# Storing the list of targets between the loads of x, and the list of sources behind them

### What is the reference?

```python
h = _layernorm(x)                                  # x: 6250 x 256
z = jnp.einsum('nd,hdf->nhf', h, W)                # 4 heads of 64
es = jnp.einsum('nhf,hf->nh', z, att[:, :64])
ed = jnp.einsum('nhf,hf->nh', z, att[:, 64:])
e = leaky_relu(es[src] + ed[dst], 0.01)            # one score per edge
alpha = softmax of e over the edges of each target dst
x = x + segment_sum(alpha * z[src], dst)
x = x + experts(_layernorm(x))
```

### Which lines change?

The target list is loaded first as before, but it is stored between the second and the third load of x; the source list is loaded and stored behind all loads of x. Each list has a semaphore of its own: GpSimd's first gathers wait for the target list's store, the gathers of the visits' rows for the source list's too. GpSimd's memset of `clear` waits until the search's comparison and the `steps_up` behind it are done.

```diff
-        ids_out = sem("ids_out")
+        ids_out = [sem(f"ids_out{k}") for k in range(2)]
...
             sp.wait_ge(blank, 2)
-            for k, (to, edges) in enumerate(((srcI, src), (dstI, dst))[::-1]):
+            def load_edges(k):
+                to, edges = ((srcI, src), (dstI, dst))[k]
                 for p0, p1 in ((0, RFULL // 16 * 16), (RFULL // 16 * 16, RFULL)):
-                    sp.dma_start(to[p0:p1, :], edges[p0 * RE:p1 * RE].rearrange("(p t) -> p t", t=RE)).then_inc(edges_in[1 - k], 16)
-                sp.dma_start(to[RFULL:RUNS, 0:RTAIL], edges[RFULL * RE:EDGES].rearrange("(p t) -> p t", t=RTAIL)).then_inc(edges_in[1 - k], 16)
+                    sp.dma_start(to[p0:p1, :], edges[p0 * RE:p1 * RE].rearrange("(p t) -> p t", t=RE)).then_inc(edges_in[k], 16)
+                sp.dma_start(to[RFULL:RUNS, 0:RTAIL], edges[RFULL * RE:EDGES].rearrange("(p t) -> p t", t=RTAIL)).then_inc(edges_in[k], 16)
+            def store_edges(k):
+                sp.wait_ge(edges_in[k], 48)
+                sp.dma_start(ids[k, :].rearrange("(r e) -> r e", r=RUNS), (srcI, dstI)[k][:, :]).then_inc(ids_out[k], 16)
+            load_edges(1)
...
                 sp.dma_start(X[:, c * C:c * C + full, :],
                              x[c * C * P:(c * C + full) * P, :].rearrange("(t p) d -> p t d", p=P)).then_inc(x_in[c], 16)
+                if c == 1:
+                    store_edges(1)
             sp.dma_start(X[0:TAIL, NT - 1, :], x[(NT - 1) * P:NODES, :]).then_inc(x_in[-1], 16)
-            for k, of in ((1, dstI), (0, srcI)):
-                sp.wait_ge(edges_in[k], 48)
-                sp.dma_start(ids[k, :].rearrange("(r e) -> r e", r=RUNS), of[:, :]).then_inc(ids_out, 16)
+            load_edges(0)
+            store_edges(0)
             sp.wait_ge(made, 7)
...
+            pool.wait_ge(look, K["steps_at"])
             pool.memset(clear[:, :], 0.0).then_inc(made, 1)
-            pool.wait_ge(ids_out, 32)
+            pool.wait_ge(ids_out[1], 16)
             for part in range(2):
                 pool.wait_ge(look, K["tiles_at"][part])
...
             pool.wait_ge(planned, 1)
+            pool.wait_ge(ids_out[0], 16)
             for k in (1, 0):
```

### What does the profiler show before the change?

One profiled execution on the slowest core, in us unless ns is written; L12 is line 12 of the kernel. 1 busy time (PEld: TensorE's weight loads), 2 busy tenths in 40 slices (PEclk: granted clock), 3 DMA queues, 4 the chain that ended last, 5 costly groups with the idle time before them and its releaser, 6 DMA issues. The chain is left out here.

```text
span 2112.2 us, 38581 instructions
## 1 busy us (share of the span) xinstructions
PE 1510.0 (71%) x8406; PEld 1110.0 (53%) x8407; DVE 1340.3 (63%) x3350; ACT 1042.0 (49%) x3606; POOL 1321.3 (63%) x1207
## 2 busy tenths in 40 slices
PE   6810256666766677676666564847999999999998
PEld 6600133443434344344334342215888888888887
DVE  7612556766766676676666678854666666666665
ACT  1500267677667767757556644531333333333333
POOL 4776777777777777777777742301455556555555
PEclk9955577767767776777777776765999999999999
DMA  6412456556555655644444421538122232222231
GB/s 231 147 41 74 149 164 170 151 159 172 160 154 165 175 151 159 172 113 111 110 114 110 110 72 36 171 47 351 30 47 45 45 49 46 45 44 46 46 48 24
DMA packets 144258, 235.15 MB, mean 111 GB/s; under 512 B 36177, under 2 KB 105049, under 8 KB 141722
## 3 DMA queue, kind: packets, MB, share of 16 engines
q0 software_dynamic: 65248, 143.26, 28.7%
q1 hardware_dynamic: 78906, 90.95, 12.9%
HBM read 179.62 MB, written 56.35 MB: 112 GB/s over the span
## 5 line engine op out<-in xcount | busy, mean ns | idle before, releaser
L990 POOL DMA_INDIRECT z<-zt,srcV x832 | 801.3, 963 | 263.9 <-issue 179.5
L1083 PE MATMUL ups<-z,hot 128*128 128x260 f32 x1664 | 631.6, 532 | 205.5 <-ACT z L1008 157.5
L1008 ACT ACTIVATE z<-z 128x64 f32<-128x64 f32 x2496 | 606.6, 332 | 5.3 <-ACT z L1020 4.8
L1083 PEld LDWEIGHTS ups<-z,hot 128*128 128x128 f32 x1664 | 397.0, 260 | 401.4 <-DVE acc L887 227.5
L887 DVE TENSOR_TENSOR acc<-ups,acc 128x260 f32 x832 | 349.6, 420 | 240.3 <-PE ups L1083 221.8
L1612 POOL DMA_INDIRECT out_dram<-y,dest x112 | 232.7, 2078 | 243.1 <-ACT y L1713 218.2
L1648 PE MATMUL hps<-exT,w 128*128 128x256 f16 x2736 | 310.3, 274 | 6.8 <-issue 5.5
L1659 PE MATMUL yps<-w,hparts 128*128 x2688 | 302.6, 273 | 0.0
L1648 PEld LDWEIGHTS hps<-exT,w 128*128 x2736 | 267.1, 98 | 43.2 <-issue 11.0
L1659 PEld LDWEIGHTS yps<-w,hparts 128*128 128x128 f16 x2688 | 262.8, 98 | 30.0
L1701 ACT ACTIVATE h<-hps,b1T 128x256 f32<-128x256 f32 x456 | 185.1, 472 | 61.7 <-PE hps L1648 45.9
(11 more groups left out here) (323 smaller groups left out, 1510.2 us busy)
## 6 DMA issues: line engine op xcount, KB each, us to landing
wraw<-in_L_ffn_W_dram SPq DMA_DIRECT2D x64, 256.0 KB, 4.1
wsplit<-wparts SPq DMA_DIRECT2D x64, 256.0 KB, 3.2
w<-wsplit SPq DMA_DIRECT2D x16, 1024.0 KB, 22.0
z<-zt,srcV POOLq DMA_INDIRECT x832
xnd<-xnorm SPq DMA_DIRECT2D x7, 896.0 KB, 4.9
x<-in_x_dram SPq DMA_DIRECT2D x6, 896.0 KB, 10.0
out_dram<-x SPq DMA_DIRECT2D x6, 896.0 KB
zt<-zsb SPq DMA_DIRECT2D x7, 520.0 KB, 3.2
```

The lines of the kernel that those rows point to most:

```text
L990: pool.indirect_dma_start(out=z[:, g % 2, j, :], out_offset=None, in_=zt[:, :], in_offset=bass.IndirectOffsetOnAxis(ap=K["srcV"][:, n:n + ...
L1008: ins = act.activation(part, part, ACT.Copy, scale=z[:, h, j, D + hd:D + hd + 1])
L1083: pe.matmul(ups[j % NB][:, 0:ZW], hot[:, (j // HB) % 2, j % HB, :], z[:, h, j, :], start=True, stop=True).then_inc(multiplied, 1)
```

### How fast was the old version?

| | |
|---|---|
| median of 3 runs | 2112.01 us (2111.83 to 2112.74) |
| the profiled execution, its own time | 2113.99 us |
| the profiled execution, span in the trace | 2112.2 us |
| TensorE busy | 1510.0 us (71%) |
| VectorE busy | 1340.3 us (63%) |
| GpSimd busy | 1321.3 us (63%) |
| ScalarE busy | 1042.0 us (49%) |
| mean granted TensorE clock | 0.798 |

### What did the forecast say?

The prediction took GpSimd's issue sequence to set the first stage's end, with only its start waited for. From 2112.0 us it subtracted 7.2 us for the earlier first gather, giving 2104.8 us, range 2100.5 to 2108.5.

### Faster or slower?

Run time stayed within half a per cent, down by 0.47%.

The changed kernel takes 2102.22 us in the median of 6 runs (2098.63 to 2103.98), against 2111.92 us before (2110.76 to 2112.74): 9.70 us less, ratio 0.9953 with a 95% interval of 0.9942 to 0.9964. The profiled execution took 2103.04 us, with a span of 2101.3 us in the trace. Lines behind the diff have new numbers; L523 of before is now L535, L516 is L528, L990 is L1003, L581 is L594.

A forecast was written before the change was run, and what follows sets the result against it.

The forecast's parts named there:

- The way to a slower time that the prediction named: Shifted gathers or later stages meet VectorE work or a lower granted clock, ending near 2118 us; chance of slower 0.03.
- the source list's store was the last wait: First stage: only GpSimd's start is waited for, 21.75 us, ended by that store; afterwards the first tile numbers, at 27.23 us.
- about 22 us: SyncE's queue: target store goes out near 11.8 us, after two x loads at 2.07 us each, and is there by then.
- The 9.9 us that the prediction allowed for the landing: Bound for the target store's landing: the old one, issued at 24.65 us, was in memory by 34.55 us.
- 7.2 us for the order: GpSimd's first gather moves from 34.55 to about 27.3 us, 7.2 us earlier, and everything behind the barrier with it.
- the comparison unchanged: VectorE's comparison in the search stays at 6.63 us for 6400 elements, its plain rate, though the memset moves behind it.
- the forecast's alternative near 2101.5 us: Should VectorE's comparison shorten, the tile numbers come up to 3 us sooner still, for a time near 2101.5 us.

### Why was the prediction right in direction and range, and short by 2.6 us?

The forecast was 2104.8 us, in a range of 2100.5 to 2108.5 us; the kernel took 2102.22 us.

**The main cause.** The first stage ends when GpSimd has issued 50 gathers, 14 gathers and 49 scatters one behind the other, and this row began 9.44 us earlier (34.55 to 25.11 us). Of these, 6.42 us came because the first gather no longer waits for the store of the source list, and 3.02 us because VectorE's comparison in the search no longer shares its time with GpSimd's memset, so that the tile numbers, the next thing the gather waits for, are ready sooner. Between the transfers of the row GpSimd was idle for 0.30 us each time in both kernels, and ScalarE and VectorE had been idle for over 61 us when the barrier opened:

```profile
193.13 1.28 ACT L1013 ACT_TABLE_LOAD   x1 [61.53 <-PEq L96]
193.17 0.29 DVE L736 COPY row_ps<-iota 128x128 f32<-128x128 f32 x1 [64.46 <-PEq L96]
```

So the gain reached the end: the next stage's first gather moved by 9.70 us (193.86 to 184.16 us) and the kernel's time by 9.70 us (2111.92 to 2102.22 us). The span of the profiled executions fell by 10.9 us; the 1.2 us more are smaller than the spread of the changed kernel's runs (5.35 us), and nothing is claimed for them. The way to a slower time that the prediction named, later stages that give the gain back, does not show.

**The step that held: the source list's store was the last wait.** The prediction said that without it the first gather would wait for the tile numbers alone. With the transfers' order changed and the memset left in place, the first gather moved to 28.13 us and the kernel took 2106.36 us beside 2111.54 us. How much of this the split of the wait gives alone, and how much the target store's earlier place, was not run. The target store landed at 18.5 us in the changed kernel, where the prediction had about 22 us: it took the mean of all seven x loads, 2.07 us, for the first two, which took 1.04 us together, so the store went out at 8.63 us and not near 11.8 us. The 9.9 us that the prediction allowed for the landing fit by luck: it was a bound from the old store, which had landed 6.4 us after its issue, and the new one took 9.9 us. With 5.7 us to spare the difference is without effect.

**A term that was a little too large.** The prediction counted 7.2 us for the order, putting the first gather at the end of the tile numbers' last operation. It was 6.42 us (34.55 to 28.13 us): the gather's record begins 0.90 us behind that end (27.23 to 28.13 us; 24.21 to 25.11 us in the changed kernel).

**The step that failed: "the comparison unchanged".** The prediction read the 6.63 us that VectorE's comparison takes for 6400 elements as its plain rate, because its last 3 us had no memset beside it. Those last 3.35 us were the whole of its work; until GpSimd's memset ended it had stood still. With the memset behind it the comparison took 3.60 us, and the tile numbers came 3.02 us earlier. With half of the memset ahead (1.59 us) it took 4.89 us, which excludes the reading that it merely runs at half rate throughout, and it ended 3.35 us behind that half, as it did behind the whole. The arithmetic fits: 3.08 + 3.35 is 6.43 us, and the remaining 0.2 us is the time by which the comparison's record begins ahead of the memset's. This term, named as the forecast's alternative near 2101.5 us, is the 3 us that was missing.

The trace before held two signs of it, in two casts of VectorE: one of 7 elements, beside a memset of GpSimd, and one of 896 elements. VectorE's timeline, then GpSimd's:

```profile
8.24 0.62 DVE L247 CAST run_heads<-dstI 112x7 f32<-112x7 int32 x1 [3.50 <-DMA dstI<-in_dst_dram]
...
120.47 0.63 DVE L426 CAST vr<-vrI 128x896 f32<-128x896 int32 x1 [7.48 <-DMA vrI<-ids,tile]
```
```profile
8.59 0.25 POOL L510 MEMSET corner<- 128x128 f32 x1
```

The cast of 7 elements took as long as the one of 896 and ended at 8.86 us, 0.02 us behind the memset (8.84 us); where it began only at 8.91 us, with half of the memset ahead of the search, it took 0.17 us. And 0.63 us for 896 elements, from int32 to f32 as in the comparison, scales to an estimate of 4.5 us for 6400, well under 6.63 us; the cast is another operation, so this is a hint and no price.

The Trainium skill has this mechanism: "Advanced Engine Details and Errata", Mode Summary under VectorE Performance Modes, says that VectorE's second port is shared with GpSimd and that GpSimd's instructions and VectorE's two-port ones block each other. Its section Instruction Support lists `tensor_scalar` and `cast` among the operations with a two-port mode. The traces agree that the two block each other: 6.63 us beside the memset, 3.60 us without. That the port is the reason, no run shows. By the figures of the Trainium skill's "VectorE: DVE Perf Modes" (Side-by-side: where the cycles go; 0.96 GHz, two elements a cycle) an estimate for reading 6400 elements is 6400 / 2 / 0.96 = 3.33 us, and 3.50 us with the 158 cycles that it adds for filling and starting. Measured were 3.35 us from the end of GpSimd's operation and 3.60 us for the whole record.

**The two parts are not a sum of independent gains.** The memset's move alone, in the kernel before, made the comparison quick and the tile numbers early (24.20 us), and the kernel took 2112.64 us beside 2111.54 us, no difference: the first gather waited for the source list's store until 33.92 us. It is worth its 3 us only after the store has left the path. With the source list's load back ahead of the x loads the changed kernel took 2102.17 us, no difference either.

### What carries over to other kernels?

Where one semaphore counts two transfers and the first consumer needs one of them, split it, and let the needed one go out ahead of the large loads; then look for the next wait, for it decides how much of the old wait comes back. A long VectorE record beside a GpSimd record may be standing still: subtract the end of GpSimd's operation from the end of VectorE's, and compare with a record of the same kind that had no GpSimd operation beside it, before taking its length for its cost. Put a memset of GpSimd where the VectorE operation that it holds has slack behind it, as the 50-element cast here, which lost 3 us and did not delay the search.

### What did the runs show of the hardware?

The comparison's end lay 3.34 to 3.35 us behind the end of GpSimd's last operation, whether that was a memset of 3.08 us, one of 1.59 us, or a small operation that ended at 9.77 us. The 50-element cast took 0.19 us with no memset beside it, 1.66 us beside the half memset and 3.15 us beside the whole one, ending 0.04 us behind it each time. The memset itself kept its length (3.08 us, 1.59 us for the half) in all of these. Not every VectorE operation stood still: in the kernel before, two memsets of VectorE, of 896 elements and 0.81 us each, began and ended inside an operation of GpSimd that lasted from 2.60 to 7.96 us.

```profile
2.94 0.81 DVE L234 MEMSET dstI<- 112x896 int32 x1
3.88 0.81 DVE L235 MEMSET srcI<- 112x896 int32 x1
...
16.30 0.19 DVE L260 CAST nodeF<-nodeI 128x50 f32<-128x50 int32 x1
```
```profile
2.60 5.36 POOL L504 IOTA numberI<- 128x6272 int32 x1
```

The Trainium skill's "SBUF — State Buffer", in Who interferes with whom, says that whoever issues first gets the shared pair for the whole instruction. The starts of the records do not settle this here: the comparison's record begins at 9.51 us and the memset's at 9.71 us, and the cast's at 13.28 us and the memset's at 13.31 us, and both times VectorE waited. In the first case GpSimd was already busy with a small operation (9.48 to 9.77 us), with the memset close behind; in the second it was not, the starts are 0.03 us apart, and whether a record's start is the moment of taking the port stays open.
